# Moving the last output-weight group of an attention kernel into its main loop

### What does this kernel compute?

```python
mod = (silu(c) @ wmod).reshape(2, 6, 1, 512)
sa, ca, ga, sb, cb, gb = (mod[:, k] for k in range(6))
ga = (2 * (ga >= 0) - 1) * maximum(abs(ga), 0.25)
gb = (2 * (gb >= 0) - 1) * maximum(abs(gb), 0.25)
h = layernorm(x) * (1 + ca) + sa
x = x + ga * attention(h)        # 32 heads, latent K/V of 64, last step: out @ w_o (4096 x 512)
h = layernorm(x) * (1 + cb) + sb
x = x + gb * (h @ W.T + bias + lora(h))
```

### What was edited?

- The output weights of the last group go to a tile of their own, `wo_last`, which lies where `wq_in` was. It is loaded once the keys of all groups are absorbed.
- VectorE multiplies each of its four 128x512 parts by the gate `ga`, in slots 20, 21, 22 and 24. ScalarE rounds them in slots 24 to 27, GpSimd makes the low parts in slots 25, 28, 29 and 31; they go to the query weights' tiles `wh` and `wl`. The eight such steps behind the loop (four on ScalarE, two each on VectorE and GpSimd) are gone, and head 27's low part goes from VectorE to GpSimd.
- The two halves of the last projection are added to `x2` with no gating, and each half's statistics are taken right behind its sum.
- GpSimd multiplies the last 128 columns of the FFN weights and of the LoRA weights by `gb`; the last piece of the output is then one addition, where it was a multiplication and an addition.
- The last chunk of the section SCALE_B is summed behind the loop, not in slot 31. In slot 30 head 20 is projected behind the weighted latents, not ahead of them.

```diff
+GATED_AT, HIGH_AT, LOW_AT = (20, 21, 22, 24), (24, 25, 26, 27), (25, 28, 29, 31)
...
-SUMMED_IN = {..., SCALE_B: (23, 26, 30, 31)}
+SUMMED_IN = {..., SCALE_B: (23, 26, 30, NH)}
...
+        wo_last = sb("wo_last", [P, RAW_WQ * 2, H])
...
+                if g == 3:
+                    sp.wait_ge(absorbed, G)
+                    sp.dma_start(wo_last[:, 0:GH, :], wo_pack[G - 1]).then_inc(ld_wo_last, 16)
...
+            def gate_wo_last(h):
+                dve.wait_ge(ld_wo_last, 16)
+                dve.wait_ge(gate_ready, 1)
+                v.tensor_tensor(wo_last[:, h, :], wo_last[:, h, :], gates[:, 0, :], ALU.mult).then_inc(wo_gated, 1)
...
+                if i in GATED_AT:
+                    gate_wo_last(GATED_AT.index(i))
...
-            wo_low(NH - 5)
-            wo_low(NH - 3)
+            sum_sections(NH)
...
             values_low(G - 1)
-            wo_low(NH - 1)
...
-                v.tensor_tensor(y[:, cols], s_bank[k][:, 0:H // 2], gates[:, 0, cols], ALU.mult).then_inc(dve_step, 1)
-                chain[0] += 1
-                if k == 1:
-                    dve.wait_ge(x2_ready, 1)
-                    v.bn_stats(stats[:, 0, :], x2[:, halves[0]])
-                dve.wait_ge(dve_step, chain[0])
-                v.tensor_tensor(x2[:, cols], x2[:, cols], y[:, cols], ALU.add).then_inc(x2_ready, 1)
+                v.tensor_tensor(x2[:, cols], x2[:, cols], s_bank[k][:, 0:H // 2], ALU.add).then_inc(x2_ready, 1)
+                dve.wait_ge(x2_ready, k + 1)
+                last = v.bn_stats(stats[:, k, :], x2[:, cols])
...
+                if k < len(PIECES) - 1:
+                    link(v.tensor_tensor(y[:, cols], ffn_bank(k), gates[:, 1, cols], ALU.mult))
+                    dve.wait_ge(xb_ready, 1)
+                    v.tensor_tensor(y[:, cols], y[:, cols], x2[:, cols], ALU.add).then_inc(y_ready, 1)
+                else:
+                    v.tensor_tensor(y[:, cols], ffn_bank(k), x2[:, cols], ALU.add).then_inc(y_ready, 1)
...
+            def split_wo_last(h):
+                act.wait_ge(wo_gated, h + 1)
+                act.wait_ge(q_done, queries_by(G - 1))
+                a.activation(wo_split(NH - GH + h)[0], wo_last[:, h, :], ACT.Copy).then_inc(wo_hi_last_ready, 1)
...
-            split_wo(NH - 4)
             copy_weighed(G - 1)
-            split_wo(NH - 3)
             values_high(G - 1)
-            split_wo(NH - 2)
-            split_wo(NH - 1)
...
+            def wo_low_last(h):
+                pool.wait_ge(wo_hi_last_ready, h + 1)
+                pool.wait_ge(q_done, queries_by(G - 1))
+                hi, lo = wo_split(NH - GH + h)
+                gp.tensor_tensor(lo, wo_last[:, h, :], hi.bitcast(fp32), ALU.subtract).then_inc(wo_lo_last_ready, 1)
...
+            gp.tensor_tensor(w_ffn_sb[:, :, cols], w_ffn_sb[:, :, cols],
+                             gates[:, 1, cols].unsqueeze(1).broadcast_to((P, HC, cols.stop - cols.start)),
+                             ALU.mult).then_inc(last_gated, 1)
+            pool.wait_ge(lora_b_ready, 1)
+            gp.tensor_tensor(lora_b_sb[:, cols], lora_b_sb[:, cols], gates[:, 1, cols], ALU.mult).then_inc(last_gated, 1)
```

More of the change, by code:

```diff
@@ L48 @@
 SUM_AT = {GATE_A: 0, SHIFT_B: 1, GATE_B: 2, SCALE_B: 0}
-SUMMED_IN = {GATE_A: (2, 3, 4, 5), SHIFT_B: (10, 11, 11, 12), GATE_B: (15, 15, 18, 18), SCALE_B: (23, 26, 30, 31)}
+SUMMED_IN = {GATE_A: (2, 3, 4, 5), SHIFT_B: (10, 11, 11, 12), GATE_B: (15, 15, 18, 18), SCALE_B: (23, 26, 30, NH)}
 def build(nc, x, small, w_lat, wq_pack, rope_pack, wv_pack, wo_pack, w_mod, w_mod_a,
@@ L97, in build @@
         qb_lo = sb("qb_lo", [P, P], f32r)
-        wq_in = sb("wq_in", [P, RAW_WQ, GH, WQ_COLS])
+        raw_wq = ExitStack()
+        wq_in = sb("wq_in", [P, RAW_WQ, GH, WQ_COLS], where=raw_wq)
+        raw_wq.close()
+        wo_last = sb("wo_last", [P, RAW_WQ * 2, H])
         rope_in = sb("rope_in", [P, RAW_WQ, 2, GH, RD])
@@ L197, in build @@
         o_half = sem("o_half")
-        wo_lo_dve, gate_size = sem("wo_lo_dve"), sem("gate_size")
+        gate_size = sem("gate_size")
+        ld_wo_last, wo_gated, wo_hi_last_ready, wo_lo_last_ready, bias_gated, last_gated = (
+            sem(n) for n in ("ld_wo_last", "wo_gated", "wo_hi_last_ready", "wo_lo_last_ready", "bias_gated", "last_gated"))
         pv_half, mod_summed, mod_used, extra_copied, gate_abs, gate_ready, lora_b_ready = (
@@ L241, in on_vector, with wo_split @@
             return i >= WO_LAG and i % GH == GH - 1
-        def split_on_vector(m):
-            return m in (NH - 5, NH - 3, NH - 1)
+        def wo_split(m):
+            if m >= NH - GH:
+                return wh[:, m % GH, 0].rearrange("p h d -> p (h d)"), wl[:, m % GH].rearrange("p h d -> p (h d)")
+            return wo_hi[:, m % WO_RING, :], wo_lo[:, m % WO_RING, :]
         def wo_split_by(m):
-            before = sum(split_on_vector(n) for n in range(m + 1))
-            return (wo_lo_dve, before) if split_on_vector(m) else (wo_lo_ready, m + 1 - before)
+            return (wo_lo_last_ready, m % GH + 1) if m >= NH - GH else (wo_lo_ready, m + 1)
         def ffn_bank(k):
@@ L288, in load_wo @@
                     sp.wait_ge(v_done, g - 1)
-                    sp.wait_ge(wo_lo_ready, GH * (g - 1))
+                    if g < G - 1:
+                        sp.wait_ge(wo_lo_ready, GH * (g - 1))
                 sp.dma_start(wv_in[:, g % 2], wv_pack[g]).then_inc(ld_wvo[g], 16)
-                sp.dma_start(wo_in[:, g % 2], wo_pack[g]).then_inc(ld_wvo[g], 16)
+                if g < G - 1:
+                    sp.dma_start(wo_in[:, g % 2], wo_pack[g]).then_inc(ld_wvo[g], 16)
             def load_mod(section, sections_before):
@@ L505, in values @@
             def values(g):
-                pe.wait_ge(ld_wvo[g], 32)
+                pe.wait_ge(ld_wvo[g], 32 if g < G - 1 else 16)
                 pe.wait_ge(x_ready, g + 1)
@@ L527, in project @@
                 pe.wait_ge(*wo_split_by(m))
-                cols, r = slice(h * P, (h + 1) * P), m % WO_RING
+                cols = slice(h * P, (h + 1) * P)
                 hi, lo = values_of(g)
-                mm(o_bank[:, :], lo[:, cols], wo_hi[:, r, :], start=(m == 0), stop=False)
-                mm(o_bank[:, :], hi[:, cols], wo_lo[:, r, :], start=False, stop=False)
-                mm(o_bank[:, :], hi[:, cols], wo_hi[:, r, :], start=False, stop=(m == NH - GH - 1)).then_inc(o_done, 1)
+                w_hi, w_lo = wo_split(m)
+                mm(o_bank[:, :], lo[:, cols], w_hi, start=(m == 0), stop=False)
+                mm(o_bank[:, :], hi[:, cols], w_lo, start=False, stop=False)
+                mm(o_bank[:, :], hi[:, cols], w_hi, start=False, stop=(m == NH - GH - 1)).then_inc(o_done, 1)
             def project_last_group():
@@ L545, in project_last_group @@
                         pe.wait_ge(*wo_split_by(m))
-                        cols, r = slice(h * P, (h + 1) * P), m % WO_RING
+                        cols = slice(h * P, (h + 1) * P)
                         bank = s_bank[k][:, 0:H // 2]
-                        mm(bank, lo[:, cols], wo_hi[:, r, half], start=(h == 0), stop=False)
-                        mm(bank, hi[:, cols], wo_lo[:, r, half], start=False, stop=False)
-                        last = mm(bank, hi[:, cols], wo_hi[:, r, half], start=False, stop=(h == GH - 1))
+                        w_hi, w_lo = wo_split(m)
+                        mm(bank, lo[:, cols], w_hi[:, half], start=(h == 0), stop=False)
+                        mm(bank, hi[:, cols], w_lo[:, half], start=False, stop=False)
+                        last = mm(bank, hi[:, cols], w_hi[:, half], start=False, stop=(h == GH - 1))
                     last.then_inc(o_half, 1)
@@ L569, in _ @@
                     turn_query(g + 1)
-                if r == 2 and i >= O_LAG:
+                if r == 2 and i >= O_LAG and g < G - 1:
                     project(i - O_LAG)
@@ L573, in _ @@
                     weigh_latents(g - 1, (pt_hi, pt_lo)[r - 2])
-                if r == 3 and i >= O_LAG:
+                if i >= O_LAG and (r == 3 or i == NH - 2):
                     project(i - O_LAG)
@@ L626, in _ @@
                 bank = ffn_bank(k)
+                if k == len(PIECES) - 1:
+                    pe.wait_ge(last_gated, 2)
                 for c in range(HC):
@@ L883, in _ @@
                 dve.wait_ge(o_half, k + 1)
-                v.tensor_tensor(y[:, cols], s_bank[k][:, 0:H // 2], gates[:, 0, cols], ALU.mult).then_inc(dve_step, 1)
-                chain[0] += 1
-                if k == 1:
-                    dve.wait_ge(x2_ready, 1)
-                    v.bn_stats(stats[:, 0, :], x2[:, halves[0]])
-                dve.wait_ge(dve_step, chain[0])
-                v.tensor_tensor(x2[:, cols], x2[:, cols], y[:, cols], ALU.add).then_inc(x2_ready, 1)
-            dve.wait_ge(x2_ready, 2)
-            link(v.bn_stats(stats[:, 1, :], x2[:, halves[1]]))
+                v.tensor_tensor(x2[:, cols], x2[:, cols], s_bank[k][:, 0:H // 2], ALU.add).then_inc(x2_ready, 1)
```

(24 more changed lines are left out.)

### Where does the old version spend its time?

One profiled execution on the slowest core, in us unless ns is written; L12 is line 12 of the kernel. 1 busy time (PEld: TensorE's weight loads), 2 busy tenths in 40 slices (PEclk: granted clock), 3 DMA queues, 4 the chain that ended last, 5 costly groups with the idle time before them and its releaser, 6 DMA issues.

```text
span 152.4 us, 2687 instructions; the slowest of 8 cores (150.3 to 152.4 us)
## 1 busy us (share of the span) xinstructions
PE 142.6 (94%) x889; PEld 121.7 (80%) x889; DVE 121.1 (79%) x270; ACT 98.5 (65%) x219; POOL 83.5 (55%) x90
## 2 busy tenths in 40 slices
PE   7869999799898898999899999999999999999993
PEld 7739998688787677888788887888888876889892
DVE  0299706956999989999999899899799899669723
ACT  3332517479595699787778676878796869772300
POOL 1000056916873877747775766867766887554300
PEclk9968999999999999999999999999999999999999
DMA  3899993793499895080866005964978607100002
GB/s 106 222 311 302 320 342 95 215 307 158 137 317 303 306 318 209 0 344 0 169 199 260 0 0 131 239 256 136 245 287 249 261 0 282 62 0 4 0 0 69
DMA packets 10381, 27.27 MB, mean 179 GB/s; under 512 B 1408, under 2 KB 2048, under 8 KB 9216
## 3 DMA queue, kind: packets, MB, share of 16 engines
q1 hardware_dynamic: 9936, 26.32, 53.7%
q10 hardware_dynamic: 432, 0.79, 1.7%
HBM read 26.84 MB, written 0.26 MB: 178 GB/s over the span
## 4 chain that ended last, share of the span: by engine, by line
PE 70%; DVE 18%; DMA 4%; issue 3%; ACT 2%; SPq 0%
PE ps L501 9%; PE ps L487 7%; PE ps L515 5%; PE ps L471 4%; PE ps L477 4%; PE ps L474 4%; DMA x_own<-in_x 4%; PE ps L396 4%; PE ps L530 4%; PE ps L532 3%; PE ps L531 3%; PE ps L355 3%; DVE mod_sum L660 3%; PE ps L437 2%; PE ps L630 2%
## 5 line engine op out<-in xcount | busy, mean ns | idle before, releaser
L1175 POOL TENSOR_TENSOR wo_lo<-wo_in,wo_hi 128x512 fp32r<-128x512 f32 x29 | 37.7, 1302 | 12.1 <-ACT wo_hi L1025 12.1
L1183 POOL TENSOR_TENSOR probs<-probs,row_rec 128x512 f32<-128x512 f32 x25 | 26.0, 1040 | 21.9 <-DVE row_rec L814 21.5
L1063 ACT ACTIVATE probs<-ps,neg_max 128x512 f32<-128x512 f32 x32 | 22.0, 688 | 11.0 <-DVE neg_max L846 10.3
L846 DVE TENSOR_REDUCE neg_max<-ps 128x1 f32<-128x512 f32 x32 | 21.7, 678 | 2.7 <-PE ps L477 2.7
L823 DVE TENSOR_TENSOR pt_lo<-ps,pt_hi 128x512 fp32r<-128x512 f32 x32 | 21.8, 685 | 1.9 <-ACT pt_hi L1045 1.7
L1045 ACT ACTIVATE pt_hi<-ps 128x512 fp32r<-128x512 f32 x32 | 19.1, 597 | 6.5 <-PE ps L487 6.0
L1025 ACT ACTIVATE wo_hi<-wo_in 128x512 fp32r<-128x512 f32 x32 | 19.9, 629 | 1.1 <-DMA wo_in<-in_wo_pack 1.1
L487 PEld LDWEIGHTS ps<-ident,probs 128*128 128x128 f32 x128 | 15.9, 140 | 4.8 <-DVE probs L817 0.7
L487 PE MATMUL ps<-ident,probs 128*128 128x128 f32 x128 | 19.2, 272 | 0.3 <-DVE pt_lo L823 0.3
L396 PE MATMUL ps<-ones 128*128 128x128 f32 x98 | 14.8, 313 | 1.0 <-POOL eps_ln L1121 1.0
L396 PEld LDWEIGHTS ps<-ones 128*128 128x128 f32 x98 | 14.0, 227 | 1.0 <-POOL eps_ln L1121 1.0
(11 more groups left out here) (160 smaller groups left out, 313.1 us busy)
## 6 DMA issues: line engine op xcount, KB each, us to landing
wo_in<-in_wo_pack SPq DMA_DIRECT2D x8, 1024.0 KB, 8.8
wq_in<-in_wq_pack SPq DMA_DIRECT2D x8, 512.0 KB, 11.4
wm<-in_w_mod SPq DMA_DIRECT2D x16, 256.0 KB, 6.1
wm_a<-in_w_mod_a SPq DMA_DIRECT2D x8, 256.0 KB, 9.7
rope_in<-in_rope_pack SPq DMA_DIRECT2D x8, 256.0 KB, 10.5
wv_in<-in_wv_pack SPq DMA_DIRECT2D x8, 256.0 KB, 4.5
w_ffn_sb<-in_w_ffn SPq DMA_DIRECT2D x1, 1024.0 KB, 11.2
x_rest<-in_x ACTq DMA_DIRECT2D x3, 256.0 KB, 6.2
```

Source lines behind the costliest of these rows:

```text
L846: v.reduce_max(neg_max[:, i % PROBS:i % PROBS + 1], s_bank[i % 2][:, :], AX_X, negate=True).then_inc(max_ready, 1)
L1063: a.activation(probs[:, i % PROBS, :], s_bank[i % 2][:, :], ACT.Exp, bias=neg_max[:, i % PROBS:i % PROBS + 1], accum_out=row_sum[:, i % PR ...
L1175: gp.tensor_tensor(wo_lo[:, m % WO_RING, :], wo_in[:, m // GH % 2, m % GH, :], wo_hi[:, m % WO_RING, :].bitcast(fp32), ALU.subtract).then_ ...
L1183: gp.tensor_tensor(probs[:, n % PROBS, :], probs[:, n % PROBS, :], row_rec[:, n % PROBS:n % PROBS + 1].broadcast_to((P, S)), ALU.mult).the ...
```

### What were the times without the change?

| | before |
|---|---|
| time, median of 3 runs | 155.51 us (154.64 to 155.65) |
| profiled execution, its own time | 154.15 us |
| its span on the slowest core | 152.4 us (cores 150.3 to 152.4) |
| TensorE busy | 142.6 us (94%) |
| VectorE busy | 121.1 us (79%) |
| ScalarE busy | 98.5 us (65%) |
| GpSimd busy | 83.5 us (55%) |
| the chain that ended last | TensorE 70%, VectorE 18%, DMA 4%, issue 3%, ScalarE 2% |

### Faster or slower?

Faster: a run takes 0.66% less time than it did.

In the first comparison, 20 executions of each kernel on the same chip, the kernel before took 155.5 us (median) and the changed kernel 154.45 us. The ratio is 0.9934, with a 95% interval of 0.9911 to 0.9957: 1.0 us less (0.7 to 1.4 us). In a later comparison the ratio was 0.9967 (0.9935 to 0.9998).

What follows compares the result with a forecast made beforehand. TensorE was taken as the bound up to the loop's end, with VectorE close behind. The terms summed as 2.1 - 1.4 - 0.7 - 0.3 = -0.3 us; the forecast was 155.0 us, range 153.0 to 156.8 us.

Steps and rivals of the forecast that it cites:

- VectorE gets 4.3 us of gatings against 2.0 us of idle time, so TensorE stalls for 2.1 us in slots 22 to 26.: Late loop: four gatings, 1.07 us each, make VectorE late with low parts TensorE needs soon; 2.1 us of new stalls.
- ScalarE's four roundings are absorbed.: Late loop, ScalarE 6.86 of 8 us busy from 104 us on: four more roundings counted as absorbed.
- The last modulation chunk behind the loop gives 1.4 us.: Loop's end: the chunk lies on the chain with 1.52 us; VectorE has room behind the loop, giving 1.4 us.
- The turning starts 0.7 us earlier.: Tail: weights and VectorE's chain hold up less, but modulation columns and fillers still precede the turning; only 0.7 us earlier.
- The last piece saves 0.3 us.: Output's last piece: loses one operation of 0.29 us and its link, 0.3 us.

Runs made afterwards that it cites:

- losing the tie on every core: Kernel before with the high-part rounding of head 21's output weights moved to the head of ScalarE's slot 28: 155.57 us, ratio 1.0023 (0.9985 to 1.0061).

### Why was the prediction right, and where its steps failed?

The forecast was 155.0 us, 0.5 us under the kernel before, within 1%; measured were 154.45 us, 1.0 us less. The direction and the range held. The path to them did not: the sum of its terms was 0.3 us less (which gives 155.2 us, and not the 155.0 us that was forecast), the traces of undisturbed cores show 0.1 us of that, and the rest of the gain was in no term. That the forecast came so near is in good part luck: large errors in its terms cancelled, and the gain came from elsewhere.

Some words for what follows: a slot is TensorE's stretch from the first score matmul of one head to that of the next; the turning is TensorE's transposing of the normalised rows behind the loop; filler matmuls are matmuls whose result nobody uses, put ahead of the turning; a core falls when its granted clock goes from 1.00 (2.4 GHz) to 0.50 (1.2 GHz); an undisturbed core has a mean clock over 0.996.

**The main cause of the measured outcome is that the kernel before had two delays that came by chance, and that the change removed both in passing.** With just these two taken out of the kernel before (one rounding on ScalarE moved behind its neighbour, and four more filler matmuls in the tail) and all its work kept, the ratio was 0.9935 (0.9896 to 0.9973); the whole change gave 0.9934 (0.9911 to 0.9957). On an undisturbed core that meets neither delay, the change itself was worth 0.07 us. How well the two ratios agree is partly chance, as they were measured at different times; in a second comparison, on another chip than the two edits, the change gave 0.9967 (0.9935 to 0.9998). The first comparison has no spans by core for the kernel before, so that the delays made up its 1.0 us is inferred from the later runs.

- The first is a near tie in slot 28. VectorE's normalising of head 27 and GpSimd's low part of head 21's weights started 0.05 us apart. On most cores VectorE took 0.49 us; on some it took 1.62 us, as on 2 of 8 in one trace and none of 16 in two others, and then slot 30 was 4.2 us and not 3.1 us. The time is set by the slowest of eight cores, so a delay of 1.1 us that hits one core in some executions can move the median. The change put one rounding more on ScalarE ahead of what GpSimd waits for, and GpSimd started 0.57 us behind VectorE; on none of 32 cores in four traces with these starts did VectorE lose. With the tie alone parted, the kernel before had a core at 153.3 us or more in 1 of 11 executions, and without that in 11 of 24. The time of that run alone, a ratio of 0.9970 (0.9936 to 1.0005), does not exclude zero. The Trainium skill, page "SBUF — State Buffer", section "Who interferes with whom", states that VectorE in the modes that use two ports, which a `tensor_scalar` like this one can enter, shares a pair of them with GpSimd, and that one engine has the pair for its whole instruction while the other is blocked. The lengths agree: 1.3 to 1.6 us for the one that stood, 0.5 and 1.3 us for the one that went through, and wherever VectorE stood, it ended 0.28 to 0.29 us behind the end of GpSimd's operation.
- The second is the clock in the tail. TensorE waited 0.34 us for the normalised rows, behind one-column matmuls and a few fillers, and on some cores (1, 4, 1 and none of 8 in four traces) the granted clock was then 0.50, 1.2 GHz, for some 3.5 us; such a core was 1.4 us later. In four traces of changed kernels that kept the fillers no core of 32 fell in the tail; with four of the five filler products taken out of the changed kernel, TensorE waited 0.18 us again and 4 of 8 cores fell. The Trainium skill, "TensorE: Matmul & The Clock Gate", section "What's actually happening", names the same two levels, and states that the point of a transition varies from run to run. The traces agree on the levels (0.50 and 1.00); what varied in them was whether a core fell at all, with the same list of work. By itself this delay was worth little: with the tail alone filled, the kernel before had a ratio of 0.9997 (0.9959 to 1.0035). With the tie parted, filling lowered the mean span of the slowest core by another 0.34 us, which so few executions do not resolve. How much this second delay adds to the time is therefore not shown. How the 1.0 us divides between the two is not resolved, and the shares differed between chips: of the undisturbed cores of the kernel before 6 of 195, 18 of 107 and 30 of 136 had spans of 151.7 us or more on three chips, and its median time there was 153.95, 154.88 and 155.54 us.

The steps one by one:

- *"VectorE gets 4.3 us of gatings against 2.0 us of idle time, so TensorE stalls for 2.1 us in slots 22 to 26."* The direction was right and the size was not (and 4.3 less 2.0 is 2.3). The gatings took 2.83 us on seven of eight cores, 0.68 to 0.79 us each, and not the 1.07 us that was taken from an operation beside GpSimd; on the eighth they took 3.94 us, of which 1.1 us only changed places with an operation ahead, which took 0.42 us and not 1.55 us. Slots 19 to 25 took 20.99 us as before, and only slot 26 became longer, by 0.8 us. In slot 22, where the prediction saw little room, VectorE ended the values' low part 1.38 us behind the slot's start, as before (1.37 us); in slot 26 it ended it at 1.93 us and not at 1.38 us, and TensorE waited. Of the 0.8 us about 0.5 us is this lateness; with the roundings moved out of slot 25 the lateness stayed (1.91 us) and the slot took 3.7 us and not 4.0 us.
- *"ScalarE's four roundings are absorbed."* This is the step that failed. Nothing was counted for them. They cost 0.3 us in slot 26, and they move GpSimd's starts. That decides the tie in slot 28, for good or bad: with three roundings one slot later VectorE lost it on all 8 cores (1.43 to 1.47 us), slot 30 took up to 6.8 us, and the kernel took 157.22 us, a ratio of 1.0118 (1.0077 to 1.0160) against the kernel before.
- *"The last modulation chunk behind the loop gives 1.4 us."* This failed too: nothing of it is seen. TensorE had waited only 0.25 us there in the kernel before, since it had scores, latents and projections to do in the meantime. The prediction read a chain that led through VectorE for 1.52 us as if TensorE had stood for all of it. In the changed kernel with slot 30's old order, the time from slot 31 to the values of group 6 was 6.00 us, against 5.90 us in the kernel before: the wait of 0.25 us for VectorE was gone, and one of 0.33 us for GpSimd stood in its place. No run moved the chunk alone.
- The new order in slot 30 was in no term. It made the slot 0.70 us longer than in the kernel before, and the stretch behind it 0.46 us shorter (5.44 us). With the old order the slot was 3.16 us, but 0.56 us came back behind it, so the order costs about 0.1 us.
- *"The turning starts 0.7 us earlier."* Right: 0.76 us, counted from the values of group 6 (13.24 us before, 12.48 us after). TensorE's own list from the first projection behind group 7's values to the modulation columns is 0.3 us shorter, and the wait for the rows and the hold-up of the turning are 0.5 us less.
- *"The last piece saves 0.3 us."* Right: 0.38 us from the turning on.

### What carries over to other kernels?

Where the time is that of the slowest of many cores, look at all cores of the profile, and at operations that take two lengths: a delay that hits some cores can move the median nearly as far as one that hits all. Here, losing the tie on every core made the mean span of the slowest core only 0.38 us longer than losing it by chance. Two operations of VectorE and GpSimd on SBUF that started 0.05 us apart were such a place, and moving an operation on ScalarE parted them or let VectorE lose on all cores. A chain that leads through an engine is the price of that engine's work only as far as the engine that sets the end really stood.

### What did the runs show of the hardware that was not expected?

In the near tie the engine that started first by the profile was sometimes the one that stood: VectorE started at 115.43 us and GpSimd at 115.48 us, and VectorE took 1.62 us. With the same 0.05 us on another core VectorE took 0.49 us. When GpSimd was 0.11 to 0.14 us ahead, VectorE lost on all 8 cores (1.43 to 1.47 us), likewise when it was 0.43 us ahead (1.32 to 1.33 us), and when it was 0.57 us or more behind, on none.

Behind a wait of TensorE of only 0.18 to 0.34 us, with one-column matmuls and a few fillers ahead of it, 10 of 40 cores in five traces fell to 1.2 GHz in the tail (1, 4, 1, none and 4 of 8), at a cost of 1.3 to 1.6 us each. With fillers up to the turning none of 48 did, 16 of the kernel before and 32 of the changed one.
